# Graph layer and expert layer: the second norm made per unit, rows of x1 scattered, outer products shared

## The diff under test

`LAG` falls from 6 to 5. `h2T` becomes `x1T`: the transposes and logits work on x1 with router weights from which their mean over the features is subtracted, and VectorE multiplies the logits by `rstd`. The second norm isn't applied in the first stage; its scale and shift are kept in two new fields of the row, and ScalarE (block 0) and VectorE (block 1) apply it to each unit of the first pass. The first scatter goes to a new tensor `rows_1` of 138 columns (552 bytes), without the normalised half; rows in `rows` have 262 columns. ScalarE scales the second half of the outer products into `t_out`, and VectorE adds them in one instruction.

```diff
-ROW = 2 * P + 4
+ROW = 2 * P + 6
-    LAG = 6
+    LAG = 5
+    rows_1 = nc.dram_tensor("rows_1", (NROWS, ROW - P), F32).ap()
...
@@ SyncE, loads of a unit's rows
+                    if t.index < NU:
+                        sp.dma_start(got[:, g, :, P:ROW], rows_1[bass.ds(at, TILE)].rearrange("(p j) k -> p j k", j=BLK)).then_inc(s_got[g], 16)
+                    else:
+                        sp.dma_start(got[:, g].rearrange("p j k -> p (j k)"), ...)
@@ GpSimd, scatter of a chunk
+                    wait_turn(pool, s_kept, 1, t, 1)
-                        pool.indirect_dma_start(out=rows, ..., in_=row[:, r, b, :], ...)
+                        pool.indirect_dma_start(out=rows_1, ..., in_=row[:, r, b, P:ROW], ...)
@@ ScalarE, first stage
+            def outer_terms(t):
+                if t.real:
+                    wait_turn(act, s_prod, 2, t, 2)
+                    wait_turn(act, s_oread, 2, t, 0)
+                    for b in range(G // 2):
+                        last = act.activation(t_out[:, b, :], ps_out[:, 1, b, :], ACT.Copy, scale=sig[:, t.slot(2), 1, 4 + b:5 + b])
+                    last.then_inc(s_scaled, 1)
-                norm2(t.back(4), t)
+                outer_terms(t.back(2))
                 loop_terms(t.back(2), 1)
                 times_in(t.back(1), [0])
-                copy_t(t.back(4), s_h2t_ps, s_h2t, h2T, s_logit)
-                row_weights(t.back(5))
+                copy_t(t.back(3), s_x1t_ps, s_x1t, x1T, s_logit)
+                row_weights(t.back(4))
@@ ScalarE, units
+            def normalised(t):
+                if t.index < NU:
+                    g = t.slot(GR)
+                    wait_slot(act, s_got, 16, t, 16)
+                    act.activation(got[:, g, 0, 0:P], got[:, g, 0, P:2 * P], ACT.Identity, scale=got[:, g, 0, NORM_AT:NORM_AT + 1],
+                                   bias=got[:, g, 0, NORM_AT + 1:NORM_AT + 2]).then_inc(s_unorm[0], 1)
             for k in units:
                 if k - LATE - 1 in units:
                     copy_y(unit(k - LATE - 1))
                 gelu(unit(k))
+                if k + IN + 1 in units:
+                    normalised(unit(k + IN + 1))
                 if k + IN in units:
                     tile_hi(unit(k + IN))
@@ VectorE, first stage
+            def scaled_logits(t):
+                wait_turn(dve, s_logit, 1, t, 1)
+                dve.tensor_tensor(logit[:], ps_logit, rstd[:, 1].unsqueeze(2).to_broadcast([P, G, E]), ALU.mult).then_inc(s_lsum, 1)
+            def biased_logits(t):
+                wait_turn(dve, s_lsum, 1, t, 1)
+                return own(dve.tensor_tensor(logit[:], logit[:], bg_s[:]..., ALU.add))
+                def add_out():
+                    if mid.real:
+                        wait_turn(dve, s_scaled, 1, mid, 1)
+                        wait_turn(dve, s_tin, 2, mid, 2)
+                        dve.tensor_tensor(t_sum[:, G // 2:G, :], t_out[:], t_in[:, G // 2:G, :], ALU.add).then_inc(s_oread, 1)
-                times_out(4)
+                add_out()
-                times_out(5)
-                times_out(6)
-                times_out(7)
                 add_loop(1)
+                if two.real:
+                    wait_turn(dve, s_norms, 1, t, 1)
+                    dve.tensor_copy(row[:, two.index % RING, :, NORM_AT:NORM_AT + 2].rearrange("p g r -> p r g"),
+                                    norm[:, :, 1, :]).then_inc(s_kept, 1)
@@ VectorE, end of the first stage: two chunks are routed after the last turn, not three,
@@ and the last chunk's norm is interleaved with the routing of the one before
-            last_sums(chunk(CHUNKS - 1))
-            last_norms(chunk(CHUNKS - 1))
-            place_ranks(chunk(CHUNKS - 4))
-            place_rows(chunk(CHUNKS - 4))
-            for k in range(CHUNKS - 3, CHUNKS):
-                last_two(chunk(k))
-                ...
+            last_norms = LastNorms(chunk(CHUNKS - 1), last_sums(chunk(CHUNKS - 1)))
+            place_ranks(chunk(CHUNKS - 3))
+            signed = last_two(chunk(CHUNKS - 2), last_norms)
+            last_counts(chunk(CHUNKS - 2), signed, last_norms)
+            place_rows(chunk(CHUNKS - 3))
+            signed = last_two(chunk(CHUNKS - 1), no_norms)
+            place_ranks(chunk(CHUNKS - 2))
+            last_counts(chunk(CHUNKS - 1), signed, no_norms)
+            place_rows(chunk(CHUNKS - 2))
@@ VectorE, units
+            def normalised(t):
+                if t.index < NU:
+                    g = t.slot(GR)
+                    wait_slot(dve, s_got, 16, t, 16)
+                    dve.tensor_scalar(got[:, g, 1, 0:P], got[:, g, 1, P:2 * P], got[:, g, 1, NORM_AT:NORM_AT + 1],
+                                      got[:, g, 1, NORM_AT + 1:NORM_AT + 2], ALU.mult, ALU.add).then_inc(s_unorm[1], 1)
             for k in units:
                 if k - BACK - 1 in units:
                     sum_up(unit(k - BACK - 1))
                 if k + IN - 1 in units:
                     tile_lo(unit(k + IN - 1))
+                if k + IN + 1 in units:
+                    normalised(unit(k + IN + 1))
                 hidden_hi(unit(k))
                 hidden_lo(unit(k))
@@ TensorE
-                        pe.wait_ge(s_small, 16 * 3)
+                        pe.wait_ge(s_wg_c, 1)
-                        last = pe.matmul(ps_logit[:, b, :], h2T[:, b, :], wg_s[:], start=True, stop=True)
+                        last = pe.matmul(ps_logit[:, b, :], x1T[:, b, :], wg_c[:], start=True, stop=True)
-                two = t.back(4)
+                two = t.back(3)
@@ TensorE, unit_turned
-                wait_slot(pe, s_got, 16, t, 16)
+                if t.index < NU:
+                    for j in range(BLK):
+                        wait_turn(pe, s_unorm[j], 1, t, 1)
+                else:
+                    wait_slot(pe, s_got, 16, t, 16)
```

More of the change, by code:

```diff
@@ L21 @@
 BLK = TILE // P
-ROW = 2 * P + 4
-W_AT, NEXT_AT, TOKEN_AT = 2 * P, 2 * P + 2, 2 * P + 3
+ROW = 2 * P + 6
+W_AT, NEXT_AT, TOKEN_AT, NORM_AT = 2 * P, 2 * P + 2, 2 * P + 3, 2 * P + 4
 PASSES = 2
@@ L175, in program @@
         wg_s = sb("wg_s", [P, E])
+        wg_c = sb("wg_c", [P, E])
         bg_s = sb("bg_s", [P, E])
@@ L182, in program @@
         x_t = sb("x_t", [P, 2, G, P])
-        h2T = sb("h2T", [P, G, P])
+        x1T = sb("x1T", [P, G, P])
         t_in = sb("t_in", [P, G, D])
@@ L186, in program @@
         t_loop = sb("t_loop", [P, G, D])
+        t_out = sb("t_out", [P, G // 2, D])
         gate = sb("gate", [P, 3, G])
@@ L192, in program @@
         ln_bits = sb("ln_bits", [P, 2, 2, G], I32)
-        rstd = sb("rstd", [P, 2, G])
-        shift = sb("shift", [P, 2, G])
+        norm = sb("norm", [P, 2, 2, G])
+        rstd, shift = norm[:, 0], norm[:, 1]
         logit = sb("logit", [P, G, E])
@@ L276, in program @@
         ps_mean = bank[:, 6, 0:3]
+        ps_wg_mean = bank[:, 7, 0:E]
         ps_logit = bank[:, 7, 64:64 + G * E].rearrange("p (g e) -> p g e", e=E)
@@ L313, in program @@
         s_centred = sem("gate_weights_centred")
+        s_wg_mean = sem("means_of_router_weights_in_psum")
+        s_wg_c = sem("router_weights_centred")
         s_gate = sem("gates_in_psum")
@@ L323, in program @@
         s_x1 = sem("x1_ready")
-        s_h2 = sem("h2_ready")
-        s_h2t_ps = sem("h2T_in_psum")
-        s_h2t = sem("h2T_copied")
+        s_scaled = sem("outer_products_scaled")
+        s_kept = sem("norms_kept_in_row")
+        s_x1t_ps = sem("x1T_in_psum")
+        s_x1t = sem("x1T_copied")
         s_logit = sem("logits_in_psum")
@@ L357, in program @@
         s_got = [sem(f"unit_rows_loaded{i}") for i in range(GR)]
+        s_unorm = [sem(f"block{j}_of_unit_normalised") for j in range(BLK)]
         s_xt = sem("unit_transposed")
@@ L409, in clear @@
                 for c in range(first, until):
-                    sp.dma_start(rows[c * TOKENS:c * TOKENS + TILE].rearrange("(p j) k -> p j k", j=BLK),
-                                 zero.unsqueeze(1).to_broadcast([P, BLK, ROW])).then_inc(s_blank, 16)
+                    held = rows_1 if c < E - 1 else rows
+                    wide = held.shape[1]
+                    sp.dma_start(held[c * TOKENS:c * TOKENS + TILE].rearrange("(p j) k -> p j k", j=BLK),
+                                 zero[:, 0:wide].unsqueeze(1).to_broadcast([P, BLK, wide])).then_inc(s_blank, 16)
             load_x(chunk_of(0))
@@ L470, in rows_in @@
                 if t.real:
-                    at = sp.snap(both >> 4, min_val=0, max_val=BLANK + 1)
                     g = t.slot(GR)
                     wait_slot(sp, s_out, 16 * BLK, t, 0)
-                    sp.dma_start(got[:, g].rearrange("p j k -> p (j k)"),
-                                 rows[bass.ds(at, TILE)].rearrange("(p j) k -> p (j k)", j=BLK)).then_inc(s_got[g], 16)
+                    at = sp.snap(both >> 4, min_val=0, max_val=BLANK + 1)
+                    if t.index < NU:
```

(176 more changed lines are left out.)

11 lines of the change are left out of this document (5 added, 6 removed).

## What the kernel has to compute

```python
# x: (128 batches, 128 nodes, 128 features), adj: (128, 128), 8 experts, H = 512, top 2
h = layernorm(x)
msg_in  = (adj_in  @ h + edge_bias)     * sigmoid(h @ gate_weight + bias_gate)
msg_out = (adj_out @ h + out_edge_bias) * sigmoid(h @ out_gate_weight + out_bias_gate)
x1 = x + relu(msg_in + msg_out + h * sigmoid(h @ loop_gate))
h2 = layernorm(x1)
top_w, top_i = top_k(h2 @ Wg + bg, 2);  top_w = softmax(top_w)
out = x1 + sum over the 2 chosen e of top_w[e] * (gelu(h2 @ W1[e] + b1[e]) @ W2[e] + b2[e])
```

## The kernel as it stood

| | |
|---|---|
| median time, three runs | 738.04 us (736.69 to 740.33) |
| profiled execution, time / span | 740.39 / 738.4 us |
| busy PE, DVE, ACT, POOL | 89%, 84%, 71%, 68% |
| 100 to 140 us (first stage) | PE 35.88, DVE 39.22, ACT 40.00, POOL 28.73 of 40 us; granted clock 0.99 |
| 200 to 215 us | PE 9.55, DVE 14.32, ACT 12.21, POOL 9.19 of 15 us; granted clock 0.60 |
| 225 to 240 us | PE 3.65, DVE 10.13, ACT 1.80, POOL 11.35 of 15 us; granted clock 0.50 |
| 240 to 280 us (first units) | PE 35.86, DVE 28.21, ACT 24.67 of 40 us; granted clock 0.91 |
| 430 to 450 us (first pass, no new weights) | PE 20.00, DVE 17.56, ACT 14.37, POOL 14.91 of 20 us |
| 310 to 330 us (first pass, new weights) | PE 17.26 of 20 us; 362 GB/s |

### Its profile

One profiled execution on the slowest core, in us unless ns is written; L12 is line 12 of the kernel. 1 busy time (PEld: TensorE's weight loads), 2 busy tenths in 40 slices (PEclk: granted clock), 3 DMA queues, 4 the chain that ended last, 5 costly groups with the idle time before them and its releaser, 6 DMA issues.

```text
span 738.4 us, 17622 instructions
## 1 busy us (share of the span) xinstructions
PE 655.8 (89%) x4878; PEld 597.6 (81%) x4878; DVE 619.4 (84%) x2056; ACT 524.6 (71%) x1470; POOL 501.0 (68%) x469
## 2 busy tenths in 40 slices
PE   6878998898782989989998999999999999999990
PEld 4546666666572888989988999988999999999990
DVE  5999999999996677878885888887888888888881
ACT  5789999999960666656765776766767767767760
POOL 2662776777767777756774677776677777777773
PEclk9999999999955799999999999999999999999996
DMA  8999985457223569598488555499764444444310
GB/s 307 363 354 297 341 308 172 174 181 280 94 87 128 172 175 329 167 381 261 142 298 273 165 173 155 128 340 363 226 167 120 131 122 122 131 127 116 102 40 28
DMA packets 82039, 148.45 MB, mean 201 GB/s; under 512 B 32247, under 2 KB 36352, under 8 KB 81936
## 3 DMA queue, kind: packets, MB, share of 16 engines
q1 hardware_dynamic: 62576, 100.37, 44.3%
q0 software_dynamic: 18496, 46.70, 17.5%
q10 hardware_dynamic: 864, 0.21, 0.1%
HBM read 92.37 MB, written 57.23 MB: 203 GB/s over the span
## 4 chain that ended last, share of the span: by engine, by line
PE 39%; ACT 20%; POOL 14%; issue 10%; DMA 9%; DVE 6%; SPq 1%; POOLq 0%; DVEq 0%; ACTq 0%
POOL out_dram L634 12%; DMA row<-rows 7%; ACT hs L687 6%; PE bank L1403 5%; PE bank L1391 5%; PE bank L1392 5%; PE bank L1393 5%; PE bank L1408 5%; PE bank L1404 5%; ACT row L696 5%; ACT t_loop L678 4%; ACT t_in L671 3%; PE bank L1377 3%; PE bank L1419 2%; POOL rows L591 2%
## 5 line engine op out<-in xcount | busy, mean ns | idle before, releaser
L756 ACT ACTIVATE act_f<-bank,b_t 128x256 f32<-128x256 f32 x560 | 219.6, 475 | 8.7 <-PE bank L1393 3.5
L637 POOL DMA_INDIRECT rows<-row,to_row x140 | 167.5, 1197 | 74.9 <-issue 50.3
L634 POOL DMA_INDIRECT out_dram<-row,to_row x140 | 166.6, 1190 | 63.5 <-issue 55.6
L591 POOL DMA_INDIRECT rows<-row,slot_low x128 | 136.6, 1067 | 63.0 <-issue 35.4
L1228 DVE TENSOR_TENSOR act_lo<-act_f,act_hi 128x1024 fp32r<-128x1024 f32 x140 | 171.6, 1226 | 4.8
L746 ACT ACTIVATE in_hi<-bank 128x256 fp32r<-128x256 f32 x140 | 53.8, 384 | 155.8 <-PE bank L1377 155.8
L1223 DVE CAST act_hi<-act_f 128x1024 fp32r<-128x1024 f32 x140 | 98.3, 702 | 71.2 <-ACT act_f L756 70.1
L1391 PE MATMUL bank<-in_hi,w_t 128*128 128x256 f32 x376 | 114.5, 304 | 0.0
L1393 PE MATMUL bank<-in_hi,w_t 128*128 128x256 f32 x376 | 106.5, 283 | 0.0
L1392 PE MATMUL bank<-in_lo,w_t 128*128 128x256 f32 x376 | 106.5, 283 | 0.0
L1403 PE MATMUL bank<-act_hi,w_t 128*128 128x256 f32 x376 | 100.8, 302 | 0.0
(11 more groups left out here) (225 smaller groups left out, 1651.6 us busy)
## 6 DMA issues: line engine op xcount, KB each, us to landing
row<-rows SPq DMA_DIRECT2D x140, 260.0 KB, 3.2
w_t<-w_split SPq DMA_DIRECT2D x38, 512.0 KB, 6.7
w_up<-w_split SPq DMA_DIRECT2D x18, 512.0 KB, 7.0
xs<-in_x_dram SPq DMA_DIRECT2D x16, 512.0 KB, 4.5
x_t<-in_x_turned_dram SPq DMA_DIRECT2D x16, 512.0 KB, 6.2
rows<-ends_rep SPq DMA_DIRECT2D x15, 260.0 KB, 7.5
b_t<-in_biases_dram SPq DMA_DIRECT2D x140, 2.5 KB
rows<-row,to_row POOLq DMA_INDIRECT x140, 3.3
```

Source lines behind the costliest of these rows:

```text
L591: pool.indirect_dma_start(out=rows, out_offset=bass.IndirectOffsetOnAxis(ap=slot_low[:, r, b:b + 1], axis=0), in_=row[:, r, b, :], in_offs ...
L634: pool.indirect_dma_start(out=out_rows, out_offset=at, in_=got[:, g, j, P:2 * P], in_offset=None, bounds_check=TOKENS - 1, oob_is_err=Fals ...
L637: pool.indirect_dma_start(out=rows, out_offset=at, in_=got[:, g, j, :], in_offset=None, bounds_check=NROWS - 1, oob_is_err=False).then_inc ...
L756: last = act.activation(act_f[:, s, c, :], ps_h(t, half)[:, i, :], ACT.Gelu, bias=b_t[:, w, c:c + 1])
```

## Timing with the edit

New time over old: 1.0138, so slower.

| | before | after |
|---|---|---|
| median time | 739.82 us (10 runs, 736.69 to 741.79) | 750.53 us (10 runs, 743.88 to 753.72) |
| ratio after to before | | 1.0138, 95% interval 1.0108 to 1.0168 |
| profiled execution, time / span | 740.39 / 738.4 us | 754.43 / 752.6 us |

The kernel before ran again beside the changed one, so its median here is over ten runs. The profiled execution of after is some 4 us above its median, so the spans differ by 14.2 us where the medians differ by 10.7 us.

The account below looks back on a forecast made before the run. VectorE was to bind the first stage, while TensorE is never idle in the steady stretch. 738 us less 5.5 for the turns, less 12 at the seam, plus 6 to 8 for row waits gave 728 us, range 713 to 742.

Parts of the forecast that it names:

- the 12 us that the units were to gain at the seam: Between first stage and first expert pass: units start about 12 us sooner, beyond the 5 to 6 us saved over the turns.
- ScalarE binds the first stage and VectorE will bind it after: First stage: ScalarE's turn falls from 12.16 to about 10.5 us; VectorE then sets the pace at about 11.7 us.
- 5 to 6 us saved over the turns: First stage: shorter turns, with VectorE binding at about 11.7 us, save 5 to 6 us in all.
- One scatter of eight leaves the backlog: End of first stage: chunks placed a turn earlier take one scatter of eight (8 x 1.28 us) off GpSimd's backlog.
- Row waits cost 1 to 4 us at each of about five changes of expert: First expert pass: ScalarE and VectorE wait for unit k+4's rows while new weights load, 8 us in all, summed as 6 to 8.
- In the steady stretch one small instruction per unit fits beside TensorE: Steady stretch: TensorE is never idle, so one added small instruction per unit on ScalarE and on VectorE fits beside it.
- The strongest way to the other side: Row waits stop both engines in about 16 units at 1.3 us or more, VectorE's turn doesn't shrink: about 745 us.

## Afterwards

### Why the prediction was wrong

The changed kernel was forecast at 728 us, range 713 to 742 us, and took 750.53 us against 739.82 us. The main cause of the slowdown is where ScalarE and VectorE wait for the rows of a unit: the norm of unit k+4 stands ahead of the output copy and the gelus that TensorE needs next. Making the norm one unit later, nothing else changed, took the kernel from 750.5 to 738.1 us; putting the same two waits, without any work, into the kernel before took it from 738.6 to 752.0 us. The second cause is that GpSimd's row of scatters starts later: letting the first scatter go sooner, nothing else changed, took the kernel to 741.7 us. The step of the prediction that failed by most is the 12 us that the units were to gain at the seam: 5.7 us of them came at the first unit, and nothing at the landing of the last rows, for which the units soon waited.

- **ScalarE binds the first stage and VectorE will bind it after, at about 11.7 us a turn.** Right. ScalarE's busy time fell from 40.00 to 34.06 of 40 us, VectorE's rose to 39.82, and a turn went from 12.16 to 11.66 us.
- **5 to 6 us saved over the turns.** The turns did save 4.8 us from the fourth chunk to the last, but the first turns lost 6.5 us: the fourth chunk's x1 came at 70.22 us for 63.68 us. The sum had no term for these turns. 2.0 us of the loss is within what two traces of the same code differ by; the other 4.5 us are in every trace with the shorter lag, which puts the routing of the first chunk ahead of the third x1. That this routing is what costs them was not tested.
- **One scatter of eight leaves the backlog, so the units start about 12 us sooner, beyond the 5 to 6 us of the turns.** This step failed. It took GpSimd for an engine that follows VectorE with a backlog at the end only. But its 128 scatters are one row of 178 us that starts when the zeros of all regions are written; that start slipped from 69.1 to 77.9 us, and from it GpSimd never waited for the routing. From the last x1 to the first load of rows the tail did get shorter, 23.1 us for 28.8 us, and the first unit began 3.5 us sooner, but the last rows landed at 258.7 us, where they had landed at 258.8 us, and the ninth unit began at 269.18 us, 4.1 us later than before. With the first scatter waiting for the zeros of its own tensor only, they landed at 249.4 us, the ninth unit began at 258.47 us and the kernel took 741.7 us.
- **Row waits cost 1 to 4 us at each of about five changes of expert, 6 to 8 us in all.** The mechanism was right, the size was not. From unit 9 to unit 70 the changed kernel took 10.1 us more in its trace, and this is net of what the change gives there: with the norm one unit later the same stretch took 205.9 us, 6.0 us less than the 211.9 us before. So the waits cost 16 us there between these two traces (222.0 less 205.9), whose spans differ by 18.1 us where the medians differ by 12.4. At the first units TensorE stood 7.87 us where it had stood 2.41 us, a place that the forecast didn't name: the engines waited there for the last chunk's landing and not for weights, and the later norm alone took only 0.8 us off up to unit 9.
- **In the steady stretch one small instruction per unit fits beside TensorE.** Right. From 440 to 480 us TensorE was busy for 40.00 of 40 us in both kernels; VectorE's busy time rose from 34.98 to 38.31 us and ScalarE's from 28.42 to 33.25 us.
- **The strongest way to the other side was named** as waits that stop both engines in every unit with a weight load and a turn of VectorE that doesn't shrink, about 745 us. The first half came true (ScalarE waited for rows 22 times, 56.4 us in all), the second did not. The chance of 0.11 for a slower kernel was low for this risk: before the change TensorE had already waited for rows 15 times, 18.3 us in all, later in its own order.

Each loss hid a gain. With both repaired the kernel takes 728.4 us, ratio to before 0.9877 (0.9818 to 0.9937). That this is the figure forecast is chance, as the sum behind it is another one: the ninth unit begins 6.4 us sooner than before where the forecast had 17.5 us, and from there to unit 70 the pass is 5.3 us shorter where the forecast had it 6 to 8 us longer. Even there GpSimd waits for the routing only once, 6.5 us up to 217.8 us, and has 24 scatters to go behind it.

### What to carry to other kernels

When work is moved to an engine with room, price the wait that it brings and not only its time: a wait for late data also held all that stood behind it on the engine (8.97 us on ScalarE, 7.87 us of it on TensorE), so place it behind whatever the bottleneck needs next, and no earlier than its own consumer requires. When a stage's pace is improved, look at every engine that runs back to back through it, and at what released its first instruction; a row of 128 instructions, 1.4 us apart, moved only when its start moved. A lead that the engines gained was worth nothing here until the last of several conditions, the landing of the last chunk, moved with it.

### What the runs showed of the hardware

Halving the bytes of a row (1,040 to 552) made the indirect scatter no shorter on GpSimd: 1,067 ns before, 1,099 ns after on average, with 0.3 us of issue between two; only the time to landing fell a little, 2.6 to 2.4 us. The Trainium skill, Perfetto Trace Analysis, section "DMA Instruction — SWDGE (GPSIMD)", says that the profiler's end of such an instruction is that of writing its descriptors, not of moving the data; the trace agrees, since the number of rows is the same and the time is too.

The scatters take longer at fixed places of VectorE's turn. Most take 0.97 us; in the first stage of after the same pattern returns with each turn:

```profile
149.36 1.48 POOL L605 DMA_INDIRECT rows<-row,slot_low  x1 [0.30 <-issue]
151.14 1.18 POOL L605 DMA_INDIRECT rows<-row,slot_low  x1 [0.30 <-issue]
152.63 1.11 POOL L605 DMA_INDIRECT rows<-row,slot_low  x1 [0.31 <-issue]
154.05 1.57 POOL L605 DMA_INDIRECT rows<-row,slot_low  x1 [0.30 <-issue]
155.93 0.97 POOL L605 DMA_INDIRECT rows<-row,slot_low  x1 [0.30 <-issue]
```

Each of the four longer ones starts while VectorE runs an addition of two tensors (from 149.29, 150.80, 152.22 and 153.57 us). Eight scatters took 11.7 us in the turns where eight of the short ones would take 10.2 us (an estimate, 8 times 0.97 + 0.30 us), as much as VectorE's turn of 11.66 us, so GpSimd did not catch up. The other way round: GpSimd issued a transfer at 47.28 us and subtracted two halves of weights from 47.87 to 50.37 us, and beside it a VectorE instruction on 16 columns with a median of 0.17 us took 3.00 us:

```profile
47.41 3.00 DVE L961 TENSOR_SCALAR ln_bits<-ln_tmp 128x16 int32<-128x16 int32 x1
```

The Trainium skill, SBUF — State Buffer, section "Who interferes with whom", says that VectorE in a 2-port perf mode, which `tensor_scalar` can enter, contends with GpSimd for a shared pair of ports, and that whoever issues first holds the pair for its whole instruction. The end of the slow instruction, at 50.41 us and so with GpSimd's, fits it; no run took one of the engines away to show it.
